# Last stage of a two-layer GNN kernel: one sum per variance and one copy fewer on VectorE, three intermediates kept in PSUM

### Which function is being tuned?

```python
x = _layernorm(x + _L0_gnn_ref(x, edge_index, 100000, L0_gnn_W), axis=-1)     # edge softmax and segment sum
x = _layernorm(x + _L1_gnn_ref(x, edge_attr_128, edge_weight, src, dst, ...), axis=-1)

def _L1_gnn_ref(h, edge_feat, dist, src, dst, W1, b1, W2, b2, W3, b3):
    ...
    bf = jnp.exp(-gamma * (dist[:, None] - muk) ** 2)
    bf = _ssp(bf @ W1 + b1)                  # _ssp(z) = softplus(z) - log 2
    bf = _ssp(bf @ W2 + b2)
    msg = h[src] * edge_feat * bf * cut
    node_h = jax.ops.segment_prod(msg, dst, num_segments=N)
    return _ssp(node_h @ W3 + b3)
```

### What was edited?

Each variance now computes its two sums (of means and of second moments) with one operation on a two-column slice into `bsv` or `ysv`. ScalarE writes the inverse deviations straight into `rs_all`, which is kept for all groups, so the copy into `rnode` is gone. `m` and `d1` are written over the bank `MT` that the message is computed from, and `t_` over the bank `Z3`; their SBUF buffers are gone. The waits of TensorE before it writes these banks again are for the scan and for the four additions instead of for the first reader.

```diff
--- before.py
+++ after.py
@@ -140,7 +140,7 @@
         tile1 = sb("tile1", [P, NT])
         tmp_t = sb("tmp_t", [P, NT])
         bw = sb("bw", [P, NT])
-        rnode = sb("rnode", [P, NT])
+        rs_all = sb("rs_all", [P, 2 * NT])
         ident = sb("ident", [P, P])
         iota = sb("iota", [P, P])
         ones = sb("ones", [P, P])
@@ -227,15 +227,16 @@
         h1 = take(QE)
         bf = take2(QE)
         hn, hm = take2(QUAD, F), take2(QUAD, F)
-        m, d0, d1 = take(QE), take(QE), take(QE)
+        d0 = take(QE)
         prod = take2(QE)
-        t_, y = take(QE), take2(QUAD, F)
+        y = take2(QUAD, F)
         o = take2(QUAD, F)
         bst = take2(2 * QUAD, 6)
-        (bsm, bdf, bv2, bdd, bV, bln, brs) = (take2(2 * QUAD) for _ in range(7))
+        (bdf, bdd, bV, bln) = (take2(2 * QUAD) for _ in range(4))
+        bsv, ysv = take2(2, 2 * QUAD), take2(2, QUAD)
         brc, bnm = take2(QUAD), take2(QUAD)
         yst = take2(QUAD, 6)
-        (ysm, ydf, yv2, ydd, yV, yln, yrs, ynm) = (take2(QUAD) for _ in range(8))
+        (ydf, ydd, yV, yln, yrs, ynm) = (take2(QUAD) for _ in range(6))
 
 
         banks = [ctx.enter_context(nc.psum_tensor(f"bank{i}", [P, 512], F32)) for i in range(8)]
@@ -299,9 +300,9 @@
         VAR2_OPS, VAR2_AT, SCALE_AT = 3, 2, 3
         SPLIT_OPS = 7
         SETUP_OPS = 10
-        BVAR_OPS, BV_AT = 13, 13
+        BVAR_OPS, BV_AT = 12, 12
         PROD_OPS, PROD_AT = 4, 4
-        Y_OPS, YV_AT = 14, 14
+        Y_OPS, YV_AT = 13, 13
 
 
         A1 = (0, 4, NQ // 4 * 4, NQ)
@@ -887,32 +888,31 @@
             dve.wait_ge(a_done, 3)
             dve.wait_ge(a_stored, 1)
 
-            bvar, bmul, prod_c, yc = (Chain(dve, c_bvar, BVAR_OPS), Chain(dve, c_bmul, 3),
+            bvar, bmul, prod_c, yc = (Chain(dve, c_bvar, BVAR_OPS), Chain(dve, c_bmul, 2),
                                       Chain(dve, c_prod, PROD_OPS), Chain(dve, c_y, Y_OPS))
 
-            def variance(c, stat, sm_, df_, v2_, dd_, V_, between):
-
-                c.add(v.tensor_tensor(sm_, stat[:, :, 1], stat[:, :, 4], ALU.add))
+            def variance(c, stat, sums, df_, dd_, V_, between):
+
                 c.add(v.tensor_tensor(df_, stat[:, :, 1], stat[:, :, 4], ALU.subtract))
-                c.add(v.tensor_tensor(v2_, stat[:, :, 2], stat[:, :, 5], ALU.add))
+                c.add(v.tensor_tensor(sums.rearrange("p c j -> p j c"), stat[:, :, 1:3], stat[:, :, 4:6], ALU.add))
                 between(1)
                 c.settle()
                 c.add(v.tensor_tensor(dd_, df_, df_, ALU.mult))
                 between(2)
                 c.settle()
-                c.add(v.scalar_tensor_tensor(V_, dd_, float(F) / 4, v2_, ALU.mult, ALU.add))
+                c.add(v.scalar_tensor_tensor(V_, dd_, float(F) / 4, sums[:, 1, :], ALU.mult, ALU.add))
 
             def finish_rows(q, s, between):
 
                 dve.wait_ge(c_l3, 3 * q + 3)
                 yc.begin(q)
-                yc.add(v.scalar_tensor_tensor(t_, Z3[s][:, :], 0.0, l3, ALU.max, ALU.add))
+                yc.add(v.scalar_tensor_tensor(Z3[s][:, :], Z3[s][:, :], 0.0, l3, ALU.max, ALU.add))
                 between(-1)
                 yc.settle()
                 wait_past(dve, row_ready, q - 1)
                 for j in range(QUAD):
                     yc.add(v.scalar_tensor_tensor(y[s][:, j, :], node_tiles(q)[:, j, :],
-                                                  rnode[:, bass.ds(QUAD * q + j, 1)], t_[:, j * P:(j + 1) * P],
+                                                  rs_all[:, bass.ds(2 * QUAD * q + QUAD + j, 1)], Z3[s][:, j * P:(j + 1) * P],
                                                   ALU.mult, ALU.add))
                 between(0)
                 yc.settle()
@@ -920,7 +920,7 @@
                     yc.add(v.bn_stats(yst[s][:, j, :], y[s][:, j, :]))
                 between(3)
                 yc.settle()
-                variance(yc, yst[s], ysm[s], ydf[s], yv2[s], ydd[s], yV[s], between)
+                variance(yc, yst[s], ysv[s], ydf[s], ydd[s], yV[s], between)
                 yc.end()
 
             def norm_factors(q, s, n):
@@ -929,11 +929,10 @@
                     dve.wait_ge(c_norm_r, 2 * q + 2)
                     wait_past(dve, hn_ready[0], q - 1)
                     bmul.begin(q)
-                    bmul.add(v.tensor_tensor(brc[s], brs[s][:, 0:QUAD], cut[:, bass.ds(QUAD * q, QUAD)], ALU.mult))
-                    bmul.add(v.tensor_copy(rnode[:, bass.ds(QUAD * q, QUAD)], brs[s][:, QUAD:2 * QUAD]))
+                    bmul.add(v.tensor_tensor(brc[s], rs_all[:, bass.ds(2 * QUAD * q, QUAD)], cut[:, bass.ds(QUAD * q, QUAD)], ALU.mult))
                     return
                 bmul.settle()
-                bmul.add(v.scalar_tensor_tensor(bnm[s], bsm[s][:, 0:QUAD], -0.5, brc[s], ALU.mult, ALU.mult))
+                bmul.add(v.scalar_tensor_tensor(bnm[s], bsv[s][:, 0, 0:QUAD], -0.5, brc[s], ALU.mult, ALU.mult))
                 bmul.end()
 
             def norm_rows(q, s):
@@ -959,25 +958,25 @@
                     dve.wait_ge(m_T, q + 1)
                     dve.wait_ge(bf_ready, q + 1)
                     prod_c.begin(q)
-                    prod_c.add(v.scalar_tensor_tensor(m, bf[s], kb2[:, :], MT[s][:, :], ALU.add, ALU.mult))
+                    prod_c.add(v.scalar_tensor_tensor(MT[s][:, :], bf[s], kb2[:, :], MT[s][:, :], ALU.add, ALU.mult))
                     return
                 prod_c.settle()
                 if n == 1:
                     dve.wait_ge(cont_in[s], 16 * (h + 1))
-                    prod_c.add(v.tensor_tensor(d0, m, cont[s], ALU.mult))
+                    prod_c.add(v.tensor_tensor(d0, MT[s][:, :], cont[s], ALU.mult))
                 if n == 2:
-                    prod_c.add(v.tensor_tensor(d1, m, d0, ALU.subtract))
+                    prod_c.add(v.tensor_tensor(MT[s][:, :], MT[s][:, :], d0, ALU.subtract))
                 if n == 3:
                     wait_past(dve, z3_done, q - 1)
                     start = 1.0 if isinstance(q, int) and q == 0 else prod[1 - s][:, QE - 1:QE]
-                    prod_c.add(v.tensor_tensor_scan(prod[s], d0, d1, start, ALU.mult, ALU.add))
+                    prod_c.add(v.tensor_tensor_scan(prod[s], d0, MT[s][:, :], start, ALU.mult, ALU.add))
                     prod_c.end()
 
             def row_stats(q, s, h, between):
 
                 dve.wait_ge(row_in[s], 64 * (h + 1))
                 dve.wait_ge(ur_in[s], 16 * (h + 1))
-                wait_past(dve, c_bmul, 3 * (q - 1))
+                wait_past(dve, c_bmul, 2 * (q - 1))
                 wait_past(dve, c_norm_r, 2 * (q - 1))
                 bvar.begin(q)
                 for j in range(QUAD):
@@ -985,7 +984,7 @@
                     bvar.add(v.bn_stats(bst[s][:, QUAD + j, :], node_tiles(q)[:, j, :]))
                 between(0)
                 bvar.settle()
-                variance(bvar, bst[s], bsm[s], bdf[s], bv2[s], bdd[s], bV[s], between)
+                variance(bvar, bst[s], bsv[s], bdf[s], bdd[s], bV[s], between)
                 bvar.end()
 
             def hidden(q, s):
@@ -1027,7 +1026,7 @@
                 q4, s4, h4 = back(i, s, h, 4)
                 if live(q4, NQ):
                     dve.wait_ge(c_yr, 2 * q4 + 2)
-                    v.scalar_tensor_tensor(ynm[s4], ysm[s4], -0.5, yrs[s4], ALU.mult, ALU.mult
+                    v.scalar_tensor_tensor(ynm[s4], ysv[s4][:, 0, :], -0.5, yrs[s4], ALU.mult, ALU.mult
                                            ).then_inc(ynm_ready, 1)
                 if live(q, NQ):
                     finish_rows(q, qs, beside_rows)
@@ -1178,7 +1177,7 @@
                     if live(q4, NQ) and (first == 0 or second == 1):
                         inverse_deviation(yr_c, q4, yln[s4], yrs[s4], yV[s4], 0 if first == 0 else 1)
                 if live(q1_, NQ):
-                    act.wait_ge(c_bmul, 3 * q1_ + 3)
+                    act.wait_ge(c_bmul, 2 * q1_ + 2)
                     wait_past(act, hm_ready, q1_ - 1)
                     for j in range(QUAD // 2):
                         ins = a(hn[s1_][:, j, :], G[:, bass.ds(QUAD * q1_ + j, 1), :], ACT.Identity,
@@ -1191,11 +1190,11 @@
                     basis_c.begin(i)
                     basis_c.add(a(e0, wrow[s], ACT.Square, bias=muneg[:, :]))
                     act.wait_ge(c_bvar, BVAR_OPS * i + BV_AT)
-                    inverse_deviation(norm_c, i, bln[s], brs[s], bV[s], 0)
+                    inverse_deviation(norm_c, i, bln[s], rs_all[:, bass.ds(2 * QUAD * i, 2 * QUAD)], bV[s], 0)
                     basis_c.settle()
                     basis_c.add(a(e0, e0, ACT.Exp, scale=-float(F)))
                     basis_c.end()
-                    inverse_deviation(norm_c, i, bln[s], brs[s], bV[s], 1)
+                    inverse_deviation(norm_c, i, bln[s], rs_all[:, bass.ds(2 * QUAD * i, 2 * QUAD)], bV[s], 1)
                 if live(q4, NQ):
                     act.wait_ge(ynm_ready, q4 + 1)
```

(4 more changed lines are left out.)

### What did one profiled run look like?

The page is one execution under the profiler, slowest core; times in us unless marked ns, Lnnn a source line. Parts: engine busy times, 40 slices in busy tenths (PEclk is TensorE's granted clock), DMA queues, the critical chain, the costliest instruction groups (busy, mean ns, idle before and its releaser), DMA issues.

```text
span 1157.7 us, 21481 instructions
## 1 busy us (share of the span) xinstructions
PE 689.8 (60%) x2844; PEld 366.2 (32%) x2913; DVE 1074.6 (93%) x4870; ACT 976.9 (84%) x3781; POOL 811.4 (70%) x788
## 2 busy tenths in 40 slices
PE   0677777777477777777725555555645645555560
PEld 0334333333233333333312232323323323322330
DVE  7999999999789999899938999999999999999993
ACT  1699999999489999899937988898898898898882
POOL 6777767777047777677757677777777777777634
PEclk9999999999799999999966767767677686776765
DMA  5598888888289999999953443444444344344420
GB/s 174 163 289 280 271 281 282 278 286 273 81 289 348 346 341 348 315 327 338 327 165 105 112 122 111 117 133 115 116 136 122 114 135 130 115 129 136 120 70 28
DMA packets 160925, 230.58 MB, mean 199 GB/s; under 512 B 22453, under 2 KB 102844, under 8 KB 160854
## 3 DMA queue, kind: packets, MB, share of 16 engines
q1 hardware_dynamic: 135766, 191.14, 50.3%
q0 software_dynamic: 25088, 38.81, 12.6%
HBM read 165.39 MB, written 77.09 MB: 209 GB/s over the span
## 4 chain that ended last, share of the span: by engine, by line
DVE 39%; issue 23%; POOL 23%; ACT 8%; DMA 5%; PE 1%; DVEq 1%; ACTq 0%; SPq 0%; another core or an unknown queue 0%; POOLq 0%
POOL gathered L451 18%; DVE work L973 5%; POOL work L451 5%; DVE work L914 4%; DVE work L985 4%; DMA work<-in_x,xd_idx 3%; ACT work L1101 3%; DVE work L920 3%; DVE work L984 3%; ACT ajunk L1077 3%; DVE work L1001 3%; DVE work L967 3%; DVE work L909 2%; DVE work L954 2%; DVE work L903 1%
## 5 line engine op out<-in xcount | busy, mean ns | idle before, releaser
L1232 PE MATMUL bank<-work,ident 128*128 128x512 f32 x392 | 220.0, 644 | 102.7 <-ACT work L1101 87.4
L451 POOL DMA_INDIRECT work<-in_x,xd_idx x196 | 197.0, 1005 | 112.1 <-issue 55.1
L451 POOL DMA_INDIRECT gathered<-node_rows,row_idx x196 | 213.9, 1091 | 67.1 <-issue 67.1
L490 POOL DMA_INDIRECT out_dram<-work,out_idx x196 | 194.4, 992 | 88.8 <-issue 57.3
L451 POOL DMA_INDIRECT gathered<-in_x,src_i x196 | 205.9, 1051 | 69.9 <-issue 63.6
L1334 PE MATMUL bank<-work,w2s 128*128 128x512 f32 x98 | 100.7, 1131 | 215.7 <-DVE work L995 215.7
L1101 ACT ACTIVATE work<-bank,work 128x128 f32<-128x128 f32 x784 | 221.6, 417 | 4.2 <-DVE work L668 2.4
L1077 ACT ACTIVATE ajunk<-bank 128x128 f32<-128x128 f32 x784 | 204.6, 290 | 22.3 <-ACT work L1068 13.4
L523 DVE BATCH_NORM_STATS2 work<-work 128x6 f32<-128x128 f32 x784 | 171.9, 278 | 1.9 <-DMA work<-in_x 1.9
L1077 ACT ACTIVATION_READ_ACCUMULATOR ajunk<-bank 128x1 f32 x784 | 173.5, 221 | 0.0
L1232 PEld LDWEIGHTS bank<-work,ident 128*128 128x128 f32 x392 | 63.9, 193 | 164.8 <-ACT work L1101 88.4
(11 more groups left out here) (206 smaller groups left out, 1854.2 us busy)
## 6 DMA issues: line engine op xcount, KB each, us to landing
work<-in_x SPq DMA_DIRECT2D x98, 512.0 KB
out_dram<-work SPq DMA_DIRECT2D x97, 512.0 KB
work<-decay_flat SPq DMA_DIRECT2D x49, 256.0 KB
node_rows<-work SPq DMA_DIRECT2D x49, 256.0 KB, 5.4
work<-in_weight_flat SPq DMA_DIRECT2D x49, 256.0 KB, 4.3
work<-cont_flat SPq DMA_DIRECT2D x49, 256.0 KB, 3.7
work<-in_attr SPq DMA_DIRECT2D x48, 256.0 KB
gathered<-node_rows SPq DMA_DIRECT2D x47, 256.0 KB, 2.9
```

The source lines that it names most:

```text
L451: nc.gpsimd.indirect_dma_start(dst, None, table, bass.IndirectOffsetOnAxis(ap=idx[:, t:t + 1], axis=0), bounds_check=bound, oob_is_err=Fal ...
L490: nc.gpsimd.indirect_dma_start(out, bass.IndirectOffsetOnAxis(ap=out_idx[:, t:t + 1], axis=0), o[s][:, j, :], None, bounds_check=last_node ...
L1232: mm(D[s][b][:, :], ident[:, :], xo[k][:, QUAD * b:QUAD * (b + 1), :], start=True, stop=False)
```

### What were the times without the change?

| | us | share of the span |
|---|---|---|
| median of three runs | 1160.91 (1159.41 to 1161.98) | |
| the profiled execution | 1159.46 | |
| its span | 1157.7 | |
| VectorE (DVE) busy | 1074.6 | 93% |
| ScalarE (ACT) busy | 976.9 | 84% |
| GpSimd (POOL) busy | 811.4 | 70% |
| TensorE matmul (PE) busy | 689.8 | 60% |

### What was predicted before the run?

VectorE was taken to bound the last stage; 0.15 us a step from the merged sums times 49 gave 7.4 us, taken as 7, with copy and PSUM at nothing: 1154.0 us, range 1149.0 to 1162.0 us.

### What happened to the run time?

The edit saved 0.71% of the run time.

The change takes the kernel from 1161.44 us (1159.41 to 1161.98) to 1153.05 us (1151.84 to 1153.58), medians of four runs each: 8.4 us less, ratio 0.9929 with a 95% interval of 0.9912 to 0.9947. The forecast was 1154.0 us, from a sum of 7.4 us. The profiled execution spans 1151.5 us against 1157.7.

A forecast was written before the change was run, and what follows sets the result against it.

The forecast's parts named there:

- The bound: Last stage, 49 steps of about 10.7 us: VectorE, busy 199.35 of 200 us, sets the pace, so its start-to-start distances count.
- the two sums that are issued no more: Two variances of each step: one sum less in each, 0.16 us less 0.01 for the wider one; 7.4 us over 49 steps.
- The copy is almost free: Copy at L933: counted as nothing, since the operation behind it needs the four statistics anyway; if it counts, 3.4 us.
- PSUM operands cost nothing: Message, scan's second operand and activated row in PSUM: VectorE's reads and writes there priced at nothing.
- The strongest rival: Four short L914 additions: PSUM operands cost 0.06 us each, 11.8 us less 7, ending at 1165.7 us; slower by over 0.2%: 0.14.

### Why was the prediction right, and which terms were off?

**The bound: right.** The forecast took VectorE, busy 199.35 of 200 us, as the engine that sets the last stage, and start-to-start distances as prices. The step of that engine went from 10.751 to 10.585 us; times 48 steps that is 8.0 us, and the kernel went from 1161.44 to 1153.05 us, 8.4 us less. GpSimd and ScalarE did not become the limit: VectorE is busy 199.08 of 200 us in the changed kernel.

**The main cause: the two sums that are issued no more.** The forecast priced them at 0.15 us a step, 7.4 us in all. In kernels changed so that GpSimd issues no gather and no scatter in the second half of the stage (GpSimd silent, one execution each, the differences exact to about 0.01 us), the merged sums alone shorten the step from 10.729 to 10.586 us, by 0.143 us, and the whole change shortens it to 10.550 us. So four fifths of the whole, 0.143 of 0.179 us, are this term, and without GpSimd beside it it was sized right. With GpSimd at work the merged sums alone gave 0.089 us a step and 5.3 us (3.1 to 7.5).

**The copy is almost free: right.** The forecast counted nothing for the copy of the inverse deviations, since the operation behind it waits for the row statistics in any case. Removing it alone gave 0.023 us a step and a ratio of 0.9996 (0.9984 to 1.0009); with GpSimd silent its share is 0.009 us. A second copy of the same kind behind it cost 0.046 us a step and 2.2 us. The first lies in a gap and the second does not; the mean busy times would say the opposite, 268 ns for the first and 212 ns for the second.

**PSUM operands cost nothing: they did not, and with the copy they even gave a little that was not counted.** The strongest rival, 0.06 us more on each short addition that reads PSUM, did not come: the four take 1.13 us to the next start instead of 1.15, and a 512-wide operation that writes to a bank lasts 694 ns instead of 685 and lets the next one start after the same 0.60 us. Counting nothing missed a small gain: with GpSimd silent, the PSUM operands together with the copy are worth 0.036 us a step, 1.7 us in all, of which the traces, compared place by place, give the PSUM operands 0.027 us. Against the forecast's 0.15 us the step fell by 0.166 us: 0.036 us more from here, 0.007 us less from the sums, and 0.013 us less from GpSimd, below. The Trainium skill, "VectorE: DVE Perf Modes", section "The TRN2 errata", gives a fixed part of 120 cycles to a VectorE operation from PSUM to SBUF against 58 for one from SBUF to SBUF; counted by their PSUM input the additions would have become longer, and in this trace they did not.

**What the forecast did not see: GpSimd's toll.** It treated VectorE's own distances as fixed. They are not: with GpSimd at work the step is 0.022 us longer than without it in the kernel before, 0.076 us with the merged sums alone and 0.035 us in the whole change. For the whole change this nearly cancels (0.013 us a step, 0.6 us). The forecast had no reason for that, so it is luck that it came so near: with the toll of the merged sums alone on the whole change, 0.041 us a step or 2 us of the gain would have been missing. For the parts it does not cancel: the merged sums, the removed copy and the PSUM operands, each alone, gave -0.089, -0.023 and +0.028 us a step, in sum -0.084, and together -0.166 us. Half of the gain would look like a bonus of the combination. The traces show none.

The merged sums, worth 0.143 us, lost 0.054 us of it to GpSimd when alone. The PSUM operands, worth 0.027 us, lost 0.055 us when alone, and not in every step: while GpSimd's instructions stood at one place of the step it lasted 10.69 us, 0.03 us less than the silent kernel before, and after they had slipped to another it lasted 10.77 to 10.83 us.

One place of that toll is shown outright. The small copy lasts 0.28 us when it starts in the last 0.3 us of an indirect DMA instruction of GpSimd, and ends with it (988.15 and 988.16 us in one step with the merged sums alone, and so in 38 of 39 steps there and in the kernel before); with GpSimd silent, or standing elsewhere, it lasts 0.16 us. The operation that waits for the copy was held by 0.02 us in the kernel before and by 0.09 us with the merged sums alone, and this is why the sum saved in the 4-wide variance brought nothing there: that variance took 0.44 us in both kernels, and 0.42 and 0.36 us with GpSimd silent. With the copy on a semaphore of its own the operation was not held. But the step stayed the same (10.656 against 10.662 us), because other pairs of instructions moved apart, one by 0.07 us in some steps, one by 0.06 us in others. Here curing one hold was no gain.

Left open is why VectorE is held at exactly these places, and whether by GpSimd's instructions or by the transfers that they start: the silent kernels leave out both, and GpSimd moved against VectorE's order only where it slipped by itself. Differences of 0.03 us a step between kernels with GpSimd at work are thus measured but not explained one by one.

### What carries over to other kernels?

On a full engine, price a removed instruction by how much earlier the next one can start, and look whether that one waits for something else anyway: here one small operation was worth 0.07 to 0.08 us in a busy row and 0.01 to 0.02 us in a gap. When parts of a change are timed alone beside another engine that shares the memory, their gains need not add up; read the length of the step with that engine silent before calling the rest an interaction, and print the single steps, since one execution can hold two kinds of them. An operation signalled in one chain with a slower neighbour is held by the neighbour's end, so put only what is needed into the wait.

### What did the runs show of the hardware beyond that?

In the kernel before and in the whole change GpSimd and VectorE keep a fixed phase, within 0.05 us in nearly all steps. GpSimd's eight indirect DMA instructions of a step take about 1.0 us each and 0.30 us between them, some 10.4 us (an estimate from these rows), less than VectorE's step; yet both go round in the same time, without a recorded wait, and one of the eight is longer. The kernel before, the long one and the VectorE instruction at whose side it starts:

```profile
1003.98 0.69 DVE L969 TENSOR_TENSOR work<-work 128x512 f32<-128x512 f32 x1
```

```profile
1004.25 1.31 POOL L451 DMA_INDIRECT gathered<-node_rows,row_idx  x1 [0.31 <-issue]
1005.86 1.00 POOL L451 DMA_INDIRECT gathered<-node_rows,row_idx  x1 [0.31 <-issue]
```

With the operands in PSUM, in the whole change, it is another one, beside L953, the product that still has both inputs in SBUF:

```profile
1006.37 0.69 DVE L953 TENSOR_TENSOR work<-work 128x512 f32<-128x512 f32 x1
```

```profile
1006.75 1.15 POOL L491 DMA_INDIRECT out_dram<-work,out_idx  x1 [0.30 <-issue]
1008.20 0.97 POOL L491 DMA_INDIRECT out_dram<-work,out_idx  x1 [0.30 <-issue]
```

In both, GpSimd's longer instruction starts 0.3 to 0.4 us before the end of a VectorE operation whose two inputs are in SBUF (1004.67 and 1007.06 us) and lasts 0.31 or 0.18 us longer than its neighbour. The same was seen beside L954 with the PSUM operands alone, where it lasts 1.33 us, but not in the early steps of that execution, in which GpSimd had time left and waited for ScalarE (0.56 us idle instead of 0.30): there none was lengthened. So the fixed phase looks like GpSimd running ahead until it meets such an operation and is pushed back; L968, which reads one operand from PSUM in the changed kernel, no longer pushes it. That is read from the coincidence in the traces, and was not tested by a run. It would explain why the placement in PSUM, nearly neutral for VectorE's own distances, changes where VectorE is held.

The copy is not the only operation that ends with GpSimd's instruction. In the whole change the two instructions of the normalization, L943, last 0.72 us together instead of 0.60:

```profile
1005.46 0.99 POOL L491 DMA_INDIRECT out_dram<-work,out_idx  x1 [0.30 <-issue]
```

The second of them starts in the last 0.4 to 0.5 us of this instruction (its end is 1006.45 us), and in nearly all steps it ends 0.05 us behind it, after 0.45 to 0.55 us instead of 0.34; the first, which starts with some 0.7 us to go, has its usual 0.35 us. The next operation starts no later for it.

The Trainium skill, "SBUF — State Buffer", section "Who interferes with whom", says that a VectorE instruction with two SBUF inputs contends with a GpSimd instruction that reads SBUF, and that a copy or a tensor-scalar operation in a two-port mode contends too; the rows here fit both, as coincidences in time. It also says that in such a mode whichever comes later blocks fully until the first is done. For the copy and the second normalization, which ended with GpSimd's instruction, the trace comes near that. Not for all: the first normalization starts with 0.66 us of GpSimd's instruction to go and is not lengthened (1005.78 us, 0.35 us), and in the kernel before L944, the normalization from 1009.70 to 1010.30 us, runs across the start of GpSimd's instruction at 1009.79 us, and both have their usual length (0.60 and 0.99 us). Which mode these operations ran in, no run here shows.
